# The fourth layer's recurrence, staged between batches over a ring of two PSUM banks

### What is the reference?

```python
# X: the normed input [T, D]; conv over time with 3 taps
dx = conv(X, conv_w) - X
x5 = X + dx * maa_x
t5 = tanh(x5 @ maa_w1)                          # five parts of 32
m_f = t5[f] @ maa_w2[f]      for f in w, k, v, r, g
x_f = X + dx * (maa_f + m_f)
dec = exp(-exp(time_decay + tanh(x_w @ decay_w1) @ decay_w2))
k, r, v, g = x_k @ Wk, x_r @ Wr, x_v @ Wv, silu(x_g @ Wg)
S  = forward scan(dec, k * v) + backward scan(dec, k * v)   # for each of 8 parts of v
y  = sum over the key channels of a head of r * S
y  = y * sigmoid(gate_b + dx @ gate_w)
y  = (y - mean over head) / sqrt(var over head + eps) * ln_w + ln_b
out = x + (y * g) @ Wo
```

### Which lines change?

Each tile that is carried from mixes to scans (`r`, `k`, `dec`, `g`, `gate`, `xv`) now exists twice, one for even and one for odd batches, and the mixes have tiles of their own; the room comes from unused columns of the weights' tile and from `XR`. `v` has two PSUM tiles of 1024 columns, `y` has one, and everything else goes in halves of 512 columns through a ring of two banks in one fixed order. The loops over batches are unrolled. Behind each scan step of a batch stand a few products of the next batch and of the batch in front: the streams of all engines follow that order. The first tap, the mean and the affine of the norm change engine: ScalarE does the first tap and the affine, and the mean is taken off by one product with `I - mean8`, whose result ScalarE copies and squares. GpSimd's stream is the same but for a wait on `r`.

```diff
-def wkv(nc, G, tag, w):
-
-
+def wkv(nc, G, tag, w, spare):
...
+    r, k, dec, g, gate, xv = (tile(n, True) for n in ("r", "k", "dec", "g", "gate", "xv"))
+    ca, dx, x5, t5a, xw, xk, xr, xg = (tile(n) for n in ("ca", "dx", "x5", "t5a", "xw", "xk", "xr", "xg"))
+    yg, yc, sq, rs = (tile(n) for n in ("yg", "yc", "sq", "rs"))
+    kv, Sf, Ss, Sr = (tile(n, True) for n in ("kv", "Sf", "Ss", "Sr"))
...
+    pV = [ph.ps(f"V{i}", (P, T)) for i in range(2)]
+    pY = ph.ps("Y", (P, T))
+    pC = [ph.ps(f"C{i}") for i in range(2)]
...
+    FIRST = ("t5a", "t5b", "gate", "m_w", "m_k", "d1", "m_v", "d2", "m_r", "k", "m_g", "r", "g")
+    NEXT = {0: ("t5a", "t5b", "gate"), 1: ("m_w",), 2: ("d1", "m_k"), 3: ("d2", "m_v"), 4: ("k", "m_r"), 5: ("r", "m_g"), 6: ("g",)}
+    LAST = {0: ("cen",), 1: ("var",), 6: ("out",)}
+
+    def products(b, v):
+
+        after = [(kind, b + 1) for kind in NEXT.get(v, ()) if b + 1 < B]
+        front = [(kind, b - 1) for kind in LAST.get(v, ()) if b]
+        return after + front if v == 6 else front + after
+
+    ring = [(kind, 0, h) for kind in FIRST for h in range(2)]
+    for b in range(B):
+        for v in range(HK):
+            ring += [(kind, c, h) for kind, c in products(b, v) for h in range(2)]
+    ring += [(kind, B - 1, h) for kind in ("cen", "var", "out") for h in range(2)]
+    place = {key: n for n, key in enumerate(ring)}
+
+    def bank(kind, b, h):
+        return pC[place[kind, b, h] % 2]
...
+            def product(kind, b, h):
+                n = place[kind, b, h]
+                out, cut, count = pC[n % 2], cuts[h], 2 * b + h + 1
+                if n >= 2:
+                    before = ring[n - 2]
+                    pe.wait_ge(emptied[before[0]], 2 * before[1] + before[2] + 1)
...
+                elif kind in ("d1", "k", "r", "g"):
+                    name, weights, rows = {"d1": ("w", "decay_w1", 64), "k": ("k", "Wk", P), "r": ("r", "Wr", P),
+                                           "g": ("g", "Wg", P)}[kind]
+                    pe.wait_ge(emptied["m_" + name], count)
+                    pe.matmul(out[0:rows, :], w[weights], shifted(b, h, 1), start=True, stop=False)
+                    ins = pe.matmul(out[0:rows, :], w[weights], mixed[name][:, cut], start=False, stop=True)
+                elif kind == "cen":
+                    pe.wait_ge(yg_sb, b + 1)
+                    ins = pe.matmul(out[:, :], centre[:, :], yg[:, cut], start=True, stop=True)
+                elif kind == "var":
+                    pe.wait_ge(emptied["cen"], count)
+                    ins = pe.matmul(out[:, :], w["mean8"], sq[:, cut], start=True, stop=True)
...
+            for kind in FIRST:
+                for h in range(2):
+                    product(kind, 0, h)
+            pe.wait_ge(consts, 3)
+            values(0)
+            for b in range(B):
                 for v in range(HK):
                     n = b * HK + v
+                    if n + 1 < NS:
+                        values(n + 1)
+                    if v == 0 and b:
+                        add(n - 1)
+                    for kind, c in products(b, v):
+                        for h in range(2):
+                            product(kind, c, h)
+                    if v:
+                        add(n - 1)
+            add(NS - 1)
+            for kind in ("cen", "var", "out"):
+                for h in range(2):
+                    product(kind, B - 1, h)
 
...
+                    elif kind == "cen":
+                        act.copy(yc[:, cut], src[:, :]).then_inc(yc_sb, 1)
+                        ins = act.activation(sq[:, cut], src[:, :], ACT.Square)
+                    else:
+                        ins = act.activation(rs[:, cut], src[:, :], ACT.Ln, bias=eps[:, 0:1])
+                    ins.then_inc(emptied[kind], 1)
...
+                evacuate(kind, 0)
+            for b in range(B):
+                if b + 1 < B:
                     begin(b + 1)
+                if b:
+                    evacuate("cen", b - 1)
+                if b + 1 < B:
+                    for kind in ("t5a", "t5b", "gate"):
+                        evacuate(kind, b + 1)
+                if b:
+                    evacuate("var", b - 1)
+                    deviation(b - 1)
+                if b + 1 < B:
+                    evacuate("d1", b + 1)
+                if b:
+                    shape(b - 1)
+                if b + 1 < B:
+                    evacuate("d2", b + 1)
+                    decay(b + 1)
+                    for kind in ("k", "r", "g"):
+                        evacuate(kind, b + 1)
+            evacuate("cen", B - 1)
+            evacuate("var", B - 1)
+            deviation(B - 1)
+            shape(B - 1)
 
...
+            def begin(b):
+                for h in range(2):
+                    cut, n = cuts[h], 2 * b + h + 1
+                    dve.wait_ge(ca_sb, n)
+                    dve.scalar_tensor_tensor(dx[:, cut], shifted(b, h, 1), less[:, 0:1], ca[:, cut], ALU.mult,
+                                             ALU.add).then_inc(dx1, 1)
+                    dve.wait_ge(dx1, n)
+                    dve.scalar_tensor_tensor(dx[:, cut], shifted(b, h, 2), w["conv_w"][:, 2:3], dx[:, cut], ALU.mult,
+                                             ALU.add).then_inc(dx2, 1)
+                    dve.wait_ge(dx2, n)
+                    dve.scalar_tensor_tensor(x5[:, cut], dx[:, cut], w["maa_x"], shifted(b, h, 1), ALU.mult,
+                                             ALU.add).then_inc(x5_sb, 1)
+
...
+            def mix(name, b):
+                kind = "m_" + name
+                for h in range(2):
+                    cut, n = cuts[h], 2 * b + h + 1
+                    dst = xv[b % 2] if name == "v" else mixed[name]
+                    dve.wait_ge(c_ps, place[kind, b, h] + 1)
+                    dve.scalar_tensor_tensor(dst[:, cut], bank(kind, b, h)[:, :], w["maa_" + name], dx[:, cut], ALU.add,
+                                             ALU.mult).then_inc(emptied[kind], 1)
                     if name == "v":
-                        step("mix2_v", dve.tensor_tensor(x5[:, :], x5[:, :], cur, ALU.add))
-                dve.wait_ge(S("k_sb"), b + 1)
-                dve.wait_ge(S("r_sb"), b + 1)
+                        dve.wait_ge(emptied[kind], n)
+                        dve.tensor_tensor(dst[:, cut], dst[:, cut], shifted(b, h, 1), ALU.add).then_inc(xv_sb, 1)
...
+            begin(0)
+            for name in "wkvrg":
+                mix(name, 0)
...
+            for b in range(B):
                 for v in range(HK):
+                    n, s = b * HK + v, v % 2
+                    dve.wait_ge(v_ps, n + 1)
+                    if v == 0:
+                        dve.wait_ge(emptied["k"], 2 * b + 2)
+                        dve.wait_ge(dec_sb, b + 1)
+                    dve.tensor_tensor(kv[s][:, :], pV[s][:, :], k[b % 2][:, :], ALU.mult).then_inc(kv_sb, 1)
+                    if s == 0 and n:
+                        dve.wait_ge(sum_p, n // 2)
+                    dve.wait_ge(kv_sb, n + 1)
+                    dve.tensor_tensor_scan(Sf[s][:, :], dec[b % 2][:, :], kv[s][:, :], 0.0, ALU.mult, ALU.add)
+                    dve.tensor_tensor_scan(Sb[:, s, T - 1::-1], kv[s][:, ::-1], dec[b % 2][:, ::-1], 0.0,
+                                           ALU.add, ALU.mult).then_inc(scanned, 1)
+                    if s:
+                        dve.wait_ge(scanned, n + 1)
+                        if n >= 2:
+                            dve.wait_ge(sr_sb, n - 1)
+                        dve.tensor_tensor(Ss[s][:, :], Sf[s][:, :], Sb[:, s, 1:T + 1], ALU.add).then_inc(sum_d, 1)
+                    if v == 0:
+                        if b:
+                            gated(b - 1)
+                        if b + 1 < B:
+                            begin(b + 1)
+                    if b and v == 2:
+                        scaled(b - 1)
+                    if b and v == 3:
+                        final(b - 1)
+                    if 1 <= v <= 5 and b + 1 < B:
+                        mix("wkvrg"[v - 1], b + 1)
+                    if b and v == 6:
+                        output(b - 1)
+            gated(B - 1)
+            scaled(B - 1)
+            final(B - 1)
+            output(B - 1)
...
+            wkv(nc, G, "a3", aw, spare)
```

More of the change, by code:

```diff
@@ L1853, in wkv @@
     GN_EPS = 1e-5 * 64
[L1854 to L1858, removed]
-    Sb = ph.sb("Sb", [P, 2, T + 1])
[L1860 to L1881, removed]
+    NS = B * HK
+    spare = list(spare)
+    def tile(name, pair=False):
+        if pair:
+            return [tile(f"{name}{i}") for i in range(2)]
+        return spare.pop() if spare else ph.sb(name, [P, T])
@@ new lines, in wkv @@
+    r, k, dec, g, gate, xv = (tile(n, True) for n in ("r", "k", "dec", "g", "gate", "xv"))
+    ca, dx, x5, t5a, xw, xk, xr, xg = (tile(n) for n in ("ca", "dx", "x5", "t5a", "xw", "xk", "xr", "xg"))
+    yg, yc, sq, rs = (tile(n) for n in ("yg", "yc", "sq", "rs"))
```

(218 more changed lines are left out.)

76 lines of the change are left out of this document (removed).

### Where does the old version spend its time?

The page is one execution under the profiler, slowest core; times in us unless marked ns, Lnnn a source line. Parts: engine busy times, 40 slices in busy tenths (PEclk is TensorE's granted clock), DMA queues, the critical chain, the costliest instruction groups (busy, mean ns, idle before and its releaser), DMA issues. The chain is left out here.

```text
span 2916.7 us, 49275 instructions
## 1 busy us (share of the span) xinstructions
PE 2403.8 (82%) x16668; PEld 1411.5 (48%) x16668; DVE 1748.0 (60%) x4888; ACT 1310.0 (45%) x2626; POOL 894.9 (31%) x1043
## 2 busy tenths in 40 slices
PE   4359998998999999999994888999999665765755
PEld 2136666995666667666663661222222322222322
DVE  5436664222666565655667557888787357658474
ACT  2116665444666666656664331666666421120202
POOL 0116665443566533333333310111111013214040
PEclk8659999998999999999997795999999886877867
DMA  3141112113011100000000151111110000000001
GB/s 122 12 139 31 32 32 60 50 30 115 17 30 17 26 2 16 2 17 2 1 2 3 51 175 45 32 42 30 32 42 18 32 0 0 0 0 0 0 0 29
DMA packets 78910, 93.67 MB, mean 32 GB/s; under 512 B 10050, under 2 KB 57411, under 8 KB 77011
## 3 DMA queue, kind: packets, MB, share of 16 engines
q1 hardware_dynamic: 65362, 78.00, 8.9%
q0 software_dynamic: 13312, 12.63, 2.2%
HBM read 54.67 MB, written 35.53 MB: 31 GB/s over the span
## 5 line engine op out<-in xcount | busy, mean ns | idle before, releaser
L934 ACT ACTIVATE WA<-a_E 128x1024 f32<-128x1024 f32 (+3 forms) x384 | 301.1, 815 | 162.2 <-PE a_E L873 123.5
L590 ACT COPY a1b_PT<-a1b_T 128x512 f32<-128x512 f32 (+3 forms) x288 | 153.5, 533 | 200.7 <-PE a1b_T L501 200.7
L411 POOL TENSOR_SCALAR XR<-XR,a1b_rinv 128x384 f32<-128x384 f32 (+1 forms) x192 | 161.5, 853 | 262.5 <-DVE a1b_rinv L663 262.1
L491 PE MATMUL a1b_S<-a1b_Kf,a1b_Qf 64*128 64x512 f32 (+3 forms) x1164 | 241.1, 519 | 0.0
L516 PE MATMUL a1b_O<-a1b_PT,WA 128*64 128x128 f32 x3456 | 225.8, 277 | 14.8 <-ACT WA L594 14.8
L849 PE MATMUL a_S<-a_KS,a_QS 54*128 54x512 bf16 (+3 forms) x768 | 205.2, 354 | 32.7 <-DVE a_mx L970 19.1
L658 DVE COPY a1b_PT<-a1b_T 128x128 f32<-128x128 f32 (+3 forms) x288 | 140.5, 488 | 152.7 <-PE a1b_T L501 152.7
L516 PEld LDWEIGHTS a1b_O<-a1b_PT,WA 128*64 128x64 f32 x3456 | 186.0, 137 | 81.8 <-ACT a1b_PT L590 39.7
L1917 PE MATMUL a_D<-a_Sr,WA 128*128 128x512 f32 x128 | 94.8, 883 | 135.6 <-POOL a_Sr L1901 135.6
L411 POOL TENSOR_SCALAR WA<-WA,a1b_rinv 128x128 f32<-128x128 f32 (+1 forms) x194 | 121.1, 636 | 215.6 <-DVE a1b_rinv L663 215.6
L849 PEld LDWEIGHTS a_S<-a_KS,a_QS 54*128 54x128 bf16 x768 | 60.4, 94 | 237.1 <-DVE a_mx L970 131.8
(11 more groups left out here) (405 smaller groups left out, 5203.7 us busy)
## 6 DMA issues: line engine op xcount, KB each, us to landing
WA<-in_w SPq DMA_DIRECT2D x8, 1024.0 KB, 9.9
a_QS<-qstack SPq DMA_DIRECT2D x32, 216.0 KB
a_KS<-kstack SPq DMA_DIRECT2D x32, 216.0 KB
a1b_tb<-tab SPq DMA_DIRECT2D x12, 512.0 KB
qstack<-f_parts SPq DMA_DIRECT2D x24, 256.0 KB
kstack<-f_parts SPq DMA_DIRECT2D x24, 256.0 KB, 4.0
f_slots<-f1r_zrows SPq DMA_DIRECT2D x9, 516.0 KB, 5.6
f1t_xs<-f_slots SPq DMA_DIRECT2D x9, 516.0 KB, 5.4
```

Source lines behind the costliest of these rows:

```text
L411: pool.tensor_scalar(soft(i0, u), soft(i0, u), rinv[:, n:n + 1], 1.0, ALU.mult, ALU.mult).then_inc(n_sb, 1)
L491: pe.matmul(pS[k % NB][:, 0:hi - lo], Qf[half, b0 % 2, i0 * P:(i0 + 1) * P], Kf[half, b0 % 2, lo:hi], start=True, stop=True).then_inc(s_ps, 1)
L590: act.copy(PT[:, i % 2 * HG + u, lo:hi], pT[0][:, 0:hi - lo]).then_inc(t_sb_a, 1)
L934: act.activation(PT[:, q % NP, :, off:CH], pE[q % 2][:, :, off:CH], ACT.Exp).then_inc(e_sb, 1)
```

### How fast was the old version?

| what | value |
|---|---|
| time, median of 3 (lowest to highest) | 2924.33 us (2916.97 to 2926.61) |
| the profiled execution: time, span | 2918.43 us, 2916.7 us |
| busy share of the span: PE, PEld, DVE, ACT, POOL | 82%, 48%, 60%, 45%, 31% |
| granted TensorE clock over the span (mean) | 0.898 |
| granted TensorE clock from 2338 to 2814 us, nearly all of `wkv` | 0.78 |

### What happened to the run time?

New time over old: 0.9537, so faster.

The changed kernel takes 2787.07 us (median of 8 runs, 2782.94 to 2795.62), beside 2923.74 us (8 runs, 2916.42 to 2928.92) for the kernel before on the same chip: a ratio of 0.9537, 95% interval 0.952 to 0.9554, or 136.7 us less. The forecast was 2816 us within 2794 to 2848, so the direction held and the saving was larger than the range allowed.

The account below looks back on a forecast made before the run. A batch should cost what VectorE needs: 39 + 4 x 66 + 3 x (18 + 10) + 28 = 415 us for the phase in place of 520, 105 us less, shaded slightly further to 2816 us, range 2794 to 2848 us.

Parts of the forecast that it names:

- the work that moves between the scans: VectorE's work between two scan stages: of 21.54 us some 18 us remain, ScalarE taking the first tap, mean and affine.
- lead-in of the first batch: Stretch before the first batch's scans, now in halves: may fall from 44 to 39 us.
- VectorE in four batches: scans with GpSimd's interference, and the moved work: Scan stages of four batches at 66 us each, plus 18 us of moved VectorE work for each of three.
- VectorE's waits at the first mixes, three batches: At a batch's second scan step VectorE stalls for products: 10 us per batch, counted for three batches.
- tail: Stretch behind the last batch's scans: stays near 28 us.
- The scans with GpSimd's interference stay at 66 us: A batch's scan stage on VectorE, stretched by GpSimd, was to keep its 66 us after the change.
- I take 10 us of stalls per batch: Second scan step of a batch: products take 12 us at best against a step of about 10 us; 10 us stalls assumed.
- seven products: Three first products, a sum, a `v`, the variance and the first mix, between `x5` and that mix: 12 us at best.
- The strongest way to slower: TensorE's clock stays low, its queue paces steps at 128 us a batch, ring hand-offs add: about 2935 us; slower, chance 0.03.

### Why was the prediction wrong?

The prediction had the cause and the direction. It said that VectorE is saturated under the scans and idle for two thirds of the time between two scan stages, that the change puts the middle work between scan steps, and that a batch should then cost what VectorE needs. That is the main cause of the outcome, and it is shown: with every part of the change kept but its work put back behind the eighth scan step, the kernel took 2912.83 us in place of 2787.07 us, so that the place between the scans is worth 126 of the 137 us. With the end of a batch alone put back it took 2843.47 us, with the next batch's mixes and projections alone 2867.17 us. Other parts of the change (halves, more tiles, unrolled loops, three steps moved from VectorE to ScalarE or TensorE and one folded into a weight) are worth 11 us together.

What failed was the size: the sum for the phase was 39 + 4 x 66 + 3 x (18 + 10) + 28 = 415 us, and the phase took 377. In it 66 us is a batch's scan stage, 18 us the work that moves between the scans, and 10 us what VectorE waits in a batch. Term by term:

| term of the sum | predicted, us | measured, us |
|---|---|---|
| lead-in of the first batch | 39 | 41 |
| VectorE in four batches: scans with GpSimd's interference, and the moved work | 4 x 66 + 3 x 18 = 318 | 312 - 13 = 299 |
| VectorE's waits at the first mixes, three batches | 3 x 10 = 30 | 10.4 + 2.6 = 13 |
| tail | 28 | 25 |

The first step that failed is "The scans with GpSimd's interference stay at 66 us". The moved work has the 18 us a batch that were forecast where nothing stretches it, so the 299 us leave 61 us a batch for the scans and all stretching. The interference was taken as a property of the scans, so many us for GpSimd's work wherever it falls. It depends on what VectorE does at that moment. In the kernel before GpSimd's sums and products ran for 137.9 us, 98 of them beside scans and 29 beside the multiplication by `k`, and the scans took 204.8 us where 145.8 us is undisturbed. In the changed kernel they run for 118.8 us: 40 beside scans, 44 beside instructions that read PSUM, which they do not slow, 12 while VectorE waits, and 23 beside other instructions that read SBUF alone. The scans take 176.6 us; the other instructions that read SBUF alone pay 8 us more than before, which leaves 20 us. With all work put back behind the eighth scan step the scans took 206.5 us again, so the place alone does this. That GpSimd is what stretches them was tested by cutting its work to 64 of 1024 columns: the scans fell to 2.27 and 2.29 us in the mean, and the changed kernel fell by 40 us, the kernel before by 63 us. By the ratios to the kernel before, each on its own chip, the change saves 111 us with GpSimd's work cut in place of 135, a difference of 24 us that the intervals leave uncertain by about 14 us; the rows give 20 us of it. A longer wait for GpSimd's last product at the end of each batch is not what makes it up: VectorE waited 7.8 us for the sum ahead of the gate over the four batches of the kernel before, and 8.2 us with GpSimd's work cut. The trace before gave a hint: a step of the conv with two tensors in SBUF took 3.12 us beside GpSimd's product, and 1.28 us in the first batch, where GpSimd is idle, while the multiplication by `k`, which reads PSUM, took 1.2 us at every place.

The Trainium skill, page "SBUF — State Buffer", section "Who interferes with whom", says that a VectorE instruction with two SBUF inputs contends with a GpSimd instruction that reads SBUF, that one with at most one SBUF input outside the two-port modes does not, and that whichever starts first holds the shared ports for its whole instruction. This trace agrees: the two-input scan took 4.25 us behind a GpSimd product and the instructions with one PSUM input kept their 1.38 and 1.21 us. The rule was not used for the sum; with it, the place of the mixes beside GpSimd would have counted.

The second step that failed is "I take 10 us of stalls per batch", at the second scan step: seven products were to stand between `x5` and the first mix, 12 us at best against a step of VectorE's of about 10 us. The place was right: the first mix is what VectorE waits for in the loop, 2.7 to 4.1 us, with 0.5 to 1.6 us more at the second. The size was wrong on both sides of the race. TensorE's way from the second half of `x5` to the first mix took 11 us, with its start at a low clock; here is the wait in VectorE's timeline of the changed kernel's second batch:

```profile
2474.46 0.75 DVE L2099 SCALAR_TENSOR_TENSOR a_x<-a_dx,WA,XNT 128x512 f32<-128x512 f32 x1
2475.13 1.22 DVE L2150 TENSOR_TENSOR a_kv<-a_V,XR 128x1024 f32<-128x1024 f32 x1
...
2480.89 1.23 DVE L2161 TENSOR_TENSOR a_Ss<-a_Sf,a_Sb 128x1024 f32<-128x1024 f32 x1
2486.20 1.61 DVE L2108 SCALAR_TENSOR_TENSOR a_xw<-a_C,WA,a_dx 128x512 f32<-128x512 f32 x2 [4.09 <-PE a_C L1945]
```

And VectorE's step took 7.0 us, from 2475.13 to 2482.12, not 10, since no GpSimd work fell on it (GpSimd was idle from 2471.64 to 2482.26 us). So 4 us were left. Taking 13 us of waits for 30 makes up 17 of the 38 us that the sum was too long, the scans 19.

TensorE's own rows in that stretch of the next batch, from the first half of the first product from `x5`:

```profile
2556.06 2.05 PE L1934 MATMUL a_C<-a_x,WA 128*128 128x512 f32 x2 [1.39 <-DVE a_x L2099]
...
2560.26 1.93 PE L1936 MATMUL a_C<-a_x,WA 128*32 128x512 f32 x4
2562.12 1.98 PE L1938 MATMUL a_C<-a_dx,WA 128*128 128x512 f32 x4
2563.94 1.88 PE L1975 MATMUL a_V<-WA 128*128 128x512 f32 x4
2565.66 1.88 PE L1960 MATMUL a_C<-a_sq,WA 128*128 128x512 f32 x4
2567.46 1.98 PE L1945 MATMUL a_C<-a_t5a,WA 128*128 128x512 f32 x4
```

There are six products, not seven: two from `x5`, the gate, a `v`, the variance and the first mix; the sum into `Y` stands behind the mix. The halves of the first product show the low level of the clock, 1.2 GHz, with 2.05 us for two instructions; from the second product on four instructions take 1.88 to 1.98 us. The strongest way to slower, that TensorE stays at the low clock and its ordered queue paces every step, did not come about. In the changed kernel the granted clock was 0.84 and 0.75 over these stretches of the second and third batch (2467 to 2488 and 2550 to 2571 us), 1.00 over the rest of them (2488 to 2543 and 2571 to 2625 us), where TensorE is busy for 49.4 of 55 and 48.8 of 54 us, and 0.88 to 0.95 over each of the first three batches.

The range, 54 us wide, had its low end at a saving of 130 us. The prediction named only waits and TensorE's clock as what could move the time, and said nothing of VectorE's own instructions getting shorter.

### What carries over to other kernels?

Where one engine is saturated in one stage and waits in the next, cost the merged version by that engine's busy time alone, and count as stalls only the places where the queue behind a value is longer than the step that hides it. Read a stretched instruction's undisturbed length from the same trace (here 2.29 us beside 4.36), and ask which of the moved instructions will stand beside the disturber: here those with an operand in PSUM kept their length (1.38 and 1.21 us), and those with both in SBUF paid (0.75 us became up to 2.72 us). And taking back a change in halves, 56 and 80 us against 126 us, tells how much each part carries.

### What did the runs show of the hardware that was not expected?

VectorE's scans and GpSimd's instructions held each other up in both directions. In the changed kernel, GpSimd first, then VectorE:

```profile
2450.21 2.00 POOL L1919 TENSOR_TENSOR a_Ss<-a_Sf,a_Sb 128x1024 f32<-128x1024 f32 x1 [4.67 <-DVE a_Sb L2155]
2452.28 4.20 POOL L1921 TENSOR_TENSOR a_Sr<-a_Ss,XR 128x1024 f32<-128x1024 f32 x1
...
2451.22 3.14 DVE L2154 TENSOR_TENSOR_SCAN a_Sf<-WA,a_kv 128x1024 f32<-128x1024 f32 x1
2454.28 4.36 DVE L2155 TENSOR_TENSOR_SCAN a_Sb<-a_kv,WA 128x1024 f32<-128x1024 f32 x1
```

Each ends 2.1 to 2.2 us after the one that had started before it on the other engine: the first scan after GpSimd's sum, the product after that scan, the second scan after the product. A scan of 1024 columns takes 2.27 to 2.29 us alone and up to 4.46 us beside GpSimd, and GpSimd's product of 128 x 1024, 2.35 us where nothing holds it up, takes 4.20 us here.

GpSimd gained from the new order too: its 32 products in this phase took 105.9 us before and 84.0 us after, and 105.9 us again with the changed kernel's work put back behind the eighth scan step. Its 16 sums went from 31.9 to 34.8 us.
